# Last layer norm of a decoder layer: ScalarE norms every tile, SyncE issues the stores, GpSimd only makes the roots

**Profiler page.** How to read it: one execution, slowest core, us unless ns; L and a number is a source line. 1 busy time by engine, 2 the same in 40 slices (tenths; PEclk the granted TensorE clock), 3 DMA queues, 4 the chain that set the end, 5 groups by cost and what they waited for, 6 DMA issues and landing times.

```text
span 1150.9 us, 25006 instructions
## 1 busy us (share of the span) xinstructions
PE 955.8 (83%) x8129; PEld 768.5 (67%) x8130; DVE 805.8 (70%) x1162; ACT 477.8 (42%) x1127; POOL 720.7 (63%) x469
## 2 busy tenths in 40 slices
PE   7985079998998999858888569999999999999950
PEld 4542079987897888746666457777777777777740
DVE  4899999999999998228888864444444444444435
ACT  3666334544555554426566432223332233332314
POOL 3576499999999999401001055666666766667536
PEclk9998589999999999979999869999999999999985
DMA  3262102221221122475776322222222222222227
GB/s 105 69 117 44 46 19 70 69 69 47 67 68 58 56 68 68 164 266 193 247 246 210 135 64 40 47 41 46 45 42 46 42 45 45 43 44 44 34 43 273
DMA packets 69916, 100.24 MB, mean 87 GB/s; under 512 B 9248, under 2 KB 51680, under 8 KB 68928
## 3 DMA queue, kind: packets, MB, share of 16 engines
q1 hardware_dynamic: 52816, 76.85, 21.3%
q0 software_dynamic: 15904, 18.66, 10.3%
q10 hardware_dynamic: 1152, 4.19, 0.9%
HBM read 73.82 MB, written 26.25 MB: 87 GB/s over the span
## 4 chain that ended last, share of the span: by engine, by line
PE 48%; POOL 18%; issue 17%; DVE 10%; ACT 3%; DMA 3%; SPq 0%; POOLq 0%; DVEq 0%; ACTq 0%
PE psum L766 17%; PE psum L774 11%; POOL mid L1199 9%; PE psum L776 5%; PE psum L609 3%; PE psum L589 2%; PE psum L652 2%; POOL arena L1204 2%; PE psum L758 2%; DVE arena L1582 1%; POOL arena L1190 1%; POOL arena L1210 1%; POOL arena L1223 1%; PE psum L701 1%; PE psum L592 1%
## 5 line engine op out<-in xcount | busy, mean ns | idle before, releaser
L609 PE MATMUL psum<-consts,mid 128*128 128x128 f32 x2176 | 252.2, 277 | 53.0 <-POOL mid L1199 52.9
L766 PE MATMUL psum<-arena 128*128 128x128 f16 x3408 | 286.6, 219 | 4.3 <-issue 2.8
L609 PEld LDWEIGHTS psum<-consts,mid 128*128 128x128 f32 x2176 | 247.4, 193 | 62.6 <-issue 49.3
L766 PEld LDWEIGHTS psum<-arena 128*128 x3408 | 238.3, 98 | 76.0 <-issue 9.3
L1199 POOL TENSOR_TENSOR mid<-arena 128x2304 f32<-128x2304 f32 (+1 forms) x62 | 251.3, 4074 | 9.0 <-POOL arena L1190 7.6
L774 PE MATMUL psum<-arena 128*128 x568 | 215.1, 380 | 4.9 <-DVE arena L1731 1.2
L1278 POOL DMA_INDIRECT sum_dram<-arena,mid x71 | 141.5, 1993 | 42.1 <-issue 19.8
L1740 DVE SCALAR_TENSOR_TENSOR arena<-psum,arena 128x256 f32<-128x256 f32 x71 | 34.3, 484 | 186.3 <-ACT arena L1098 156.1
L1432 DVE TENSOR_REDUCE arena<-mid 128x272 f32<-128x4624 f32 x32 | 158.8, 4964 | 1.5 <-ACT mid L900 1.0
L1098 ACT ACTIVATE arena<-psum,arena 128x256 f32<-128x256 f32 x71 | 33.7, 474 | 296.1 <-PE psum L776 296.1
L776 PE MATMUL psum<-arena 128*128 x568 | 154.8, 273 | 0.0
(11 more groups left out here) (193 smaller groups left out, 1457.5 us busy)
## 6 DMA issues: line engine op xcount, KB each, us to landing
arena<-w_t SPq DMA_DIRECT2D x64, 256.0 KB, 2.8
arena<-w_t SPq DMA_DIRECT2D x16, 1024.0 KB, 10.2
arena<-x SPq DMA_DIRECT2D x32, 128.0 KB, 2.1
arena<-x_dram SPq DMA_DIRECT2D x8, 512.0 KB, 4.8
arena<-ctx_t SPq DMA_DIRECT2D x8, 512.0 KB, 5.6
arena<-ctx SPq DMA_DIRECT2D x8, 512.0 KB, 6.3
x_dram<-mid SPq DMA_DIRECT2D x8, 512.0 KB, 3.3
arena<-sum_dram SPq DMA_DIRECT2D x8, 512.0 KB, 7.5
```

The source lines that it names most:

```text
L609: last = nc.tensor.matmul(psum[:, u, c * P:(c + 1) * P], products[half][:, w, c * P:(c + 1) * P], ident, start=(a + w == 0 and c == 0), st ...
L766: last = nc.tensor.matmul(dst, block_of(w, e, 0, c * F + j * P, P), x[:, u, c * P:(c + 1) * P], start=(k == 0 and c == 0), stop=(k == 2 an ...
```

**Timings so far.**

| what | value |
|---|---|
| time before, median of 3 runs | 1153.24 us (1153.16 to 1154.72) |
| time of the profiled execution | 1152.72 us |
| span of the profiled execution | 1150.9 us |
| first load of the last norm issued | 1119.47 us |
| last tile of ScalarE ends | 1142.61 + 1.58 = 1144.19 us |
| store of the last group issued, L1130 | 1144.22 us |
| VectorE scaling of 128x1024 f32 elements, L1730 | 755 ns |
| SyncE's waits after issuing the loads | 23.6 us for the stores, then 3.8 us |

**Reference program.**

```python
def _layernorm(x, axis=-1, eps=1e-05):
    m = jnp.mean(x, axis=axis, keepdims=True)
    v = jnp.var(x, axis=axis, keepdims=True)
    return (x - m) / jnp.sqrt(v + eps)

x = _layernorm(x + attn(x, ...), axis=-1)           # windowed attention, 16 heads, 17 keys
x = _layernorm(x + xattn(x, ctx, ctx), axis=-1)     # causal cross attention
x = _layernorm(x + ffn(x, router_w, expert_w1, expert_w2), axis=-1)   # 8 experts, top 2, gelu
return x
```

**Change tried.** ScalarE norms all four tiles of groups 0 to 6 and two tiles of group 7. VectorE norms the other two tiles of group 7 after its last shift. GpSimd keeps the roots and norms nothing. The stores move from ScalarE's queue to SyncE's, behind the loads, each with a wait for its group's tiles.

```diff
@@ SyncE
             sp.wait_ge(y_added, 16 * LOTS)
             for g in range(GROUPS3):
                 sp.dma_start(sum3[:, g], sum_group[g].rearrange("(p t) e -> p t e", p=P)).then_inc(y_loaded[g], 16)
+            for g in range(GROUPS3):
+                if g < GROUPS3 - 1:
+                    sp.wait_ge(out_ready, QT * (g + 1))
+                else:
+                    sp.wait_ge(out_ready, QT * g + QT // 2)
+                    sp.wait_ge(last_ready, QT // 2)
+                sp.dma_start(out_group[g].rearrange("(p t) e -> p t e", p=P), sum3[:, g]).then_inc(out_stored, 16)
             sp.wait_ge(out_stored, 16 * GROUPS3)
@@ ScalarE
             def norm3(g):
                 act.wait_ge(shift3_made, g + 1)
-                for t in range(QT - 1):
+                for t in range(QT if g < GROUPS3 - 1 else QT // 2):
                     nc.scalar.activation(sum3[:, g, t, :], sum3[:, g, t, :], ACT.Identity, bias=bias3[:, g, t:t + 1],
                                          scale=rstd3[:, g, t:t + 1]).then_inc(out_ready, 1)
-                act.wait_ge(out_ready, (QT - 1) * (g + 1))
-                act.wait_ge(last_ready, g + 1)
-                act.dma_start(out_group[g].rearrange("(p t) e -> p t e", p=P), sum3[:, g]).then_inc(out_stored, 16)
@@ GpSimd
             for g in range(GROUPS3):
                 root(rstd3[:, g, :], QT, B + g + 1)
-                pool.wait_ge(rstd_ready, B + g + 1)
-                t = QT - 1
-                nc.gpsimd.tensor_scalar(sum3[:, g, t, :], sum3[:, g, t, :], mean3[:, g, t:t + 1], rstd3[:, g, t:t + 1],
-                                        ALU.subtract, ALU.mult).then_inc(last_ready, 1)
@@ VectorE
             for g in range(GROUPS3):
                 finish(g)
             shift3(GROUPS3 - 1)
+            g = GROUPS3 - 1
+            for t in range(QT // 2, QT):
+                nc.vector.tensor_scalar(sum3[:, g, t, :], sum3[:, g, t, :], mean3[:, g, t:t + 1], rstd3[:, g, t:t + 1],
+                                        ALU.subtract, ALU.mult).then_inc(last_ready, 1)
```

**Predicted.** GpSimd's tile and root bound the last 31 us; without the tile, VectorE and ScalarE at 2.06 us per group. Removing 2.4 us and giving back 0.2 us gave 1153.24 - 2.2 = 1151.0 us, range 1150.2 to 1152.2 us.

**Effect.** Run time stayed within half a per cent, down by 0.3%.

The changed kernel takes 1149.28 us (median of 6 runs, 1147.93 to 1151.9) against 1153.24 us before (6 runs, 1152.36 to 1154.72). The ratio is 0.997 with a 95% interval of 0.9957 to 0.9983, so it is faster by 2.0 to 5.0 us. The predicted range of 1150.2 to 1152.2 us does not hold it.

What follows compares the result with a forecast made beforehand.

Steps and rivals of the forecast that it cites:

- The step that failed: End of the kernel: the path was followed to the stores' landing, some 2.6 us after the last issue.
- its sum: Last norm: 2.4 us off the path, some 0.2 us given back, net gain about 2.2 us.
- GpSimd's tile and root of 2.33 us per group: Last 31 us: tile of 1.24 us and root of 1.02 us set the period; ScalarE and VectorE wait for GpSimd.
- VectorE's pace of 2.04 us: Last norm: VectorE's time between groups' statistics before it had to wait; 2.06 us per group was taken.
- ScalarE's end was to move by 2.4 us: Last group: ScalarE's two tiles end at about 1141.8 us, where three ended at 1144.19 us.
- give back some 0.2 us: Last store: follows the one before by about 1.1 instead of 2.33 us, so may be held up some 0.2 us.
- the 755 ns for 1024 columns: Last group: VectorE's earlier time, from which its two tiles should end no later than ScalarE's.
- The way to the slower side: Stores behind loads: eight, one per 2.2 us from about 1130.5 us, end at 1148.1 us; kernel 1154.5 us; slower 0.05.

**Why the prediction was wrong, though it had the direction.**

**The main cause.** The kernel became faster because GpSimd finishes earlier. In both kernels the program ends only when the DRAIN at the end of GpSimd's program is over, about 6.95 us after GpSimd's last piece of work, and that is later than the last store. Counted from the first load of the last norm, GpSimd's last work ended at 24.24 us before the change and at 20.93 us after it. The end of the span moved by the same 3.3 us, from 31.4 to 28.1 us. Of this, 2.0 us is the pace: without its tiles GpSimd makes a root every 2.04 us instead of every 2.33 us, as it now waits for VectorE, and its last root ends at 20.93 instead of 22.91 us. The other 1.3 us is the tile that came behind that root. One more GpSimd tile of 1.26 us behind the last root of the changed kernel, which nobody waits for, moved the end back by 1.1 us, to 29.2 us. Moving only the last GpSimd tile to VectorE in the kernel before took 1.4 us off the end, 31.4 to 30.0 us, while the issue of the last store moved by only 0.1 us.

**The step that failed.** The prediction ended its sum at the landing of the last store, and so took what follows, without saying it, as a fixed price. SyncE's wait of 3.8 us behind the stores stood among the figures before the change, and the prediction did not ask for what. That wait was for GpSimd's drain: it fell to 2.6 us with the change, and to 0.2 us when the last two roots were taken from GpSimd as well, where the stores came last. So the sum followed ScalarE and the stores, which lost 2.2 us, where it should have followed GpSimd, which lost 3.3 us. Its point of 1151.0 us is 1.7 us above the measured 1149.28 us. Of this 1.1 us is the wrong end point. The remaining 0.6 us is well within the 95% interval of the gain, which is 3 us wide.

**What held within the part that it followed.** That GpSimd's tile and root of 2.33 us per group held up the two other engines, and that VectorE's pace of 2.04 us would show without the tile: the group now takes 2.04 us, forecast 2.06. ScalarE's end was to move by 2.4 us and moved by 24.72 - 22.27 = 2.45 us from the first load. The stores were to give back some 0.2 us and be in 2.2 us sooner; SyncE drained at 25.4 instead of 27.5 us, 2.1 us. VectorE's two tiles of the last group took 0.73 us together and were done half a microsecond before ScalarE's, though one of them took 0.41 us, about twice what the 755 ns for 1024 columns would give for its 256.

**The way to the slower side did not come.** The prediction's strongest way to a slower kernel was that the stores, behind the loads in one queue, start late and follow each other slowly, so that the last one would be in 28.6 us after the first load (1148.1 - 1119.47). All were in by 25.4 us after the first load, 2.5 us before GpSimd had drained.

**What the other parts of the change brought.** VectorE's share in the last four tiles brought nothing that can be seen: with ScalarE norming all of them the stretch was 28.0 us, against 28.1 us. The move of the stores to SyncE was not tried alone. The stores were not last in either kernel, so their move is not what shortened the end. With the stores left to it, ScalarE would have had four tiles at 0.51 us and a store issue of 0.35 us, about 2.4 us per group; by that estimate the last store would be in about 6.99 + 7 x 2.39 + 1.0 + 0.35 + 2.6 = 27.7 us after the first load, nearly level with GpSimd's drain at 27.9 us.

**The width of the range.** It was drawn around the sum alone. The changed kernel's six runs spread over 4.0 us, and the issue of the first load scattered by 4.5 us over the traces of six kernels whose edits act only behind it. A range of 2 us left little room for either. Even the right end point, with a gain of 3.3 us, would have given 1149.9 us, below the range.

**What to carry to other kernels.**

Before pricing a change to the end of a kernel, read the DRAIN at the end of every engine's program and see which ends last. In all six traces here the span ended within 0.3 us of the last drain, GpSimd's in five of them and SyncE's in the one where GpSimd had two roots less. The chain of waits did not show it: it ended with ScalarE at 1144.19 us before the change and at 1143.34 us after it. Here GpSimd's last instruction costs about 6.95 us of draining behind it, so work taken off the end of GpSimd is worth its full time until the stores come last (25.8 us after the first load in the kernel with two roots less), and work that GpSimd does late costs even when no engine waits for it. A second wait of SyncE behind the last store is a sign of this; it is not a constant, but was 3.8, 2.6 and 0.2 us in three of these kernels.

**What the runs showed of the hardware.**

GpSimd's drain ended 6.9 to 7.0 us after its last instruction in all six kernels, whether that was a root of 128x4 (1.01 to 1.03 us) or a tile of 128x256 (1.23 and 1.26 us), and whether stores were still in flight at its end, as with two roots less, or not. No other engine's drain had such a tail: in the same traces the drains of TensorE, VectorE and ScalarE ended within 0.2 us of the engine's last instruction, and SyncE's took 13 ns. What GpSimd does in the 6.95 us stays open.

The Trainium skill, "VectorE: DVE Perf Modes", section "The DRAIN you can't avoid", speaks of DRAINs of about 12 ns on all five engines from the code around a kernel. The drains here carry a line of the kernel (L132), and no run shows whether they are of that kind: SyncE's 13 ns is of that size, GpSimd's, of 7995 to 9242 ns in these traces, is not, and here the measurement decides. The Trainium skill, "Perfetto Trace Analysis", section "Sequencer-only Instruction (DRAIN, etc)", says that the profiler shows such an instruction from the moment its semaphores are met. The trace is in line with it: GpSimd's drain is shown from 1142.4 us, while its last tile runs from 1142.48 to 1143.71 us, so the 8.2 us shown hold the last tile too.
